# A new opening block, and theta and phi from four TensorE passes a tile in an attention and whitening kernel

**Trace summary.** The page is one execution under the profiler, slowest core; times in us unless marked ns, Lnnn a source line. Parts: engine busy times, 40 slices in busy tenths (PEclk is TensorE's granted clock), DMA queues, the critical chain, the costliest instruction groups (busy, mean ns, idle before and its releaser), DMA issues. The chain is left out here.

```text
span 2586.0 us, 36924 instructions
## 1 busy us (share of the span) xinstructions
PE 2509.3 (97%) x11256; PEld 1891.9 (73%) x11256; DVE 1963.2 (76%) x2621; ACT 1710.3 (66%) x2966; POOL 1367.8 (53%) x1159
## 2 busy tenths in 40 slices
PE   5999999999999999999999999999999998999998
PEld 3677777777777777777777777777777776888887
DVE  7678787878787878787878787877787774666665
ACT  4676767676767677676767676767676761555555
POOL 3466666666666666666666666656665551111111
PEclk8999999999999999999999999999999999999999
DMA  2354545454545454444545445454544444899995
GB/s 89 116 139 111 145 114 142 115 142 122 140 124 140 123 133 130 123 131 123 131 127 129 135 123 141 115 149 115 139 125 117 107 124 169 314 358 355 355 357 209
DMA packets 192316, 406.97 MB, mean 157 GB/s; under 512 B 89360, under 2 KB 93840, under 8 KB 192144
## 3 DMA queue, kind: packets, MB, share of 16 engines
q1 hardware_dynamic: 155424, 271.20, 33.1%
q0 software_dynamic: 36720, 133.71, 20.2%
HBM read 201.66 MB, written 134.22 MB: 130 GB/s over the span
## 5 line engine op out<-in xcount | busy, mean ns | idle before, releaser
L665 ACT ACTIVATE e_val<-ps_st 128x512 f32<-128x512 f32 x1024 | 594.4, 596 | 366.6 <-PE ps_st L533 364.9
L657 ACT ACTIVATE dump<-ps_scores,neg_max 128x1024 bf16<-128x1024 f32 x512 | 570.1, 1113 | 253.1 <-DVE neg_max L785 250.5
L785 DVE TENSOR_REDUCE neg_max<-ps_scores 128x1 fp32r<-128x1024 f32 x512 | 624.2, 1220 | 106.6 <-PE ps_scores L496 105.5
L941 POOL TENSOR_TENSOR e_lo<-e_val,e_hi 128x512 fp32r<-128x512 f32 x256 | 329.8, 1288 | 396.3 <-ACT e_hi L674 248.6
L562 PE MATMUL ps_oy<-e_val,g_val 128*128 128x512 f32 x1024 | 524.2, 593 | 0.0
L533 PE MATMUL ps_st<-theta,phi 97*128 97x512 f32 x1024 | 470.5, 460 | 8.3 <-PEq L977 3.7
L496 PE MATMUL ps_scores<-phi,theta 96*128 96x512 f32 x1024 | 389.5, 462 | 18.7 <-DVE g_pool L753 12.4
L936 POOL CAST e_hi<-e_val 128x512 fp32r<-128x512 f32 x384 | 263.7, 687 | 255.9 <-ACT e_val L665 146.5
L953 POOL TENSOR_TENSOR y_split<-y_val,y_split 128x1024 fp32r<-128x1024 f32 x127 | 310.9, 2448 | 90.1 <-DVE y_split L840 90.1
L923 POOL TENSOR_TENSOR x_lo<-x_raw,x_hi 128x1024 fp32r<-128x1024 f32 x126 | 313.6, 2489 | 84.8 <-ACT x_hi L632 84.8
L496 PEld LDWEIGHTS ps_scores<-phi,theta 96*128 96x128 f32 x1024 | 190.5, 192 | 161.8 <-issue 124.3
(11 more groups left out here) (183 smaller groups left out, 4775.5 us busy)
## 6 DMA issues: line engine op xcount, KB each, us to landing
x_raw<-in_xT SPq DMA_DIRECT2D x128, 512.0 KB, 5.3
x_nat<-in_xN SPq DMA_DIRECT2D x128, 512.0 KB, 5.1
y_sum<-y_val POOLq DMA_DIRECT2D x127, 512.0 KB, 5.5
y_spill<-y_val SPq DMA_DIRECT2D x127, 512.0 KB, 3.4
theta<-y_spill SPq DMA_DIRECT2D x64, 512.0 KB, 6.4
y_split<-y_spill SPq DMA_DIRECT2D x64, 512.0 KB, 6.4
out<-y_val POOLq DMA_DIRECT2D x64, 512.0 KB, 6.0
out<-x_nat POOLq DMA_DIRECT2D x64, 512.0 KB, 6.0
```

Source lines behind the costliest of these rows:

```text
L657: act.activation(dump[:, k % 2, :], half_of("chunk", k), ACT.Exp, bias=neg_max[:, t % TURNS, j:j + 1].bitcast(F32), accum_out=total[:, t % ...
L665: act.activation(e_val[:, q % RING, :], ps_st[:, q % 2, :], ACT.Exp).then_inc(s_e, 1)
L785: dve.tensor_reduce(neg_max[:, t % TURNS, j:j + 1], half_of("chunk", k), AX.X, ALU.max, negate=True).then_inc(s_max, 1)
L941: pool.tensor_tensor(e_lo[:, splits(q) % SPLIT_RING, :], e_val[:, q % RING, :], e_hi[:, splits(q) % SPLIT_RING, :].bitcast(F32), ALU.subtr ...
```

**Timings so far.**

| what | value |
|---|---|
| median of 3 runs | 2589.08 us (2588.06 to 2593.29) |
| profiled execution, own time | 2587.64 us |
| profiled execution, span | 2586.0 us |
| busy over the span: TensorE, VectorE, ScalarE, GpSimd | 97%, 76%, 66%, 53% |
| first projection pass; first score product of the stream | 13.95 us; 67.55 us |
| VectorE, rest of theta from ps_scores (L761), mean of one | 683 ns |
| VectorE, row maximum of a chunk (L785), mean of one | 1220 ns |
| VectorE, rest of an exponential (L806), mean of one | 962 ns |
| ScalarE, rounded theta from ps_scores (L637), mean of one | 578 ns |
| ScalarE, exponential and sum of a chunk (L657), mean of one, and its read of the sum | 1113 ns, 194 ns |

**Computes.**

```python
theta = x @ w_theta                      # 4096 x 32 an image
phi   = maxpool2x2(x @ w_phi)            # 1024 x 32
g     = maxpool2x2(x @ w_g)              # 1024 x 128
attn  = softmax(theta @ phi.T)           # 4096 x 1024
y     = sigma * ((attn @ g) @ w_out) + x
# whitening over all 16 images: mean m and covariance of y, L = cholesky(...)
out   = (inv(L) @ (y - m)) * gamma + beta
```

**Patch.** The first block and the opening stream become one block of their own. It loads all tiles of image 0 early, into rooms that are still unused, waits for fewer loads before its first pass, copies phi with ScalarE instead of a DMA, and works its 10 chunks (LEAD was 9) in four areas of PSUM instead of two. The barrier that cleared the semaphores between the two streams is gone.

In the stream the weights of a 256-channel projection are packed in 128 columns: theta, phi, rest of theta, rest of phi. Two passes over the rounded x use all 128 columns, two over the rest of x use the first 64: four passes in place of six. ScalarE copies the lower 64 rows out of PSUM, VectorE adds them to the upper 64, and theta and phi are formed from the sum in SBUF; the third copy of theta is made by a DMA. The step tables are new: where projections, moments, the turning of g, and the x and phi work stand, which steps of a tile split the exponentials, and which engine forms halves and rests. The g passes now follow in the same step as the theta and phi passes. The diff, cut to its core:

```diff
-    LEAD = 9
+    LEAD = 10
 
 
     CHUNK_STEPS = range(0, STEPS, STEPS // CHUNKS)
-    PROJ_STEPS = (1, 7, 11, 17, 21, 27, 31, 37)
-    MOMENT_STEPS = (15, 29, 43, 59)
-    TURN_STEP = 51
-    XHI_STEPS = (4, 10, 13, 19, 28, 29, 34, 42)
-    PHI_STEPS = (6, 12, 18, 19, 24, 33, 40, 42)
-    SPLIT = (1, 4, 6, 7)
-    REST_ON_VECTOR = (1, 4)
-    HALF_ON_SCALAR = (6,)
+    PROJ_STEPS = (1, 5, 11, 19, 21, 23, 33, 37)
+    MOMENT_STEPS = (15, 29, 43, 61)
+    TURN_STEP = 55
+    XHI_STEPS = (5, 10, 18, 21, 27, 32, 34, 42)
+    STACK_STEPS = (5, 9, 16, 21, 23, 29, 37, 41)
+    SPLIT = (0, 2, 4, 6)
+    REST_ON_VECTOR = (4,)
+    HALF_ON_SCALAR = (4, 6)
...
-        w_tp_hi = sb("w_tp_hi", [P, CC, P], F32R)
-        w_tp_lo = sb("w_tp_lo", [P, CC, P], F32R)
+        w_tp = sb("w_tp", [P, CC, P], F32R)
...
+        tp_val = sb("tp_val", [P, 2, NT])
...
+            areas = [ps_st[:, :, :].rearrange("p a n -> p (a n)"), ps_oy[:, :, :].rearrange("p a n -> p (a n)"),
+                     ps_scores[:, 0, :], ps_scores[:, 1, :]]
+            order = [0, 1, None] + list(range(2, LEAD))
+            area_of = {k: areas[n % 4] for n, k in enumerate(order)}
...
+                    load_x(0)
+                    for dst, src in ((w_t, w_theta), (w_p, w_phi)):
+                        sp.dma_start(dst[:, :, :], src.rearrange("(a p) d -> p a d", p=P)).then_inc(o_w, 16)
+                    sp.dma_start(w_gs[:, :, :], w_g.rearrange("(a p) d -> p a d", p=P)).then_inc(o_wg, 16)
+                    for k in range(1, TILES):
+                        load_x(k)
...
+                def _(pe):
+                    def project(k):
+                        slot, acc2 = k % 2, ps_scores[:, k % 2, :]
+                        acc, acc_g = acc2[:, 0:NT], acc2[:, NT:2 * NT]
+                        if k >= 2:
+                            pe.wait_ge(o_thlo, k - 1)
+                            pe.wait_ge(o_gpool, k - 1)
+                        else:
+                            pe.wait_ge(o_wlo, 4)
+                        pe.wait_ge(o_xhi, k + 1)
+                        for cc in range(CC):
+                            pe.matmul(acc, w3_hi[:, cc, :], x_hi[:, slot, cc, :], start=(cc == 0), stop=False)
+                            pe.matmul(acc, w3_lo[:, cc, :], x_hi[:, slot, cc, :], start=False, stop=False)
+                        if k == 0:
+                            pe.wait_ge(o_wlo, 5)
+                        for cc in range(CC):
+                            pe.matmul(acc_g, w_g_hi[:, cc, :], x_hi[:, slot, cc, :], start=(cc == 0), stop=False)
+                            pe.matmul(acc_g, w_g_lo[:, cc, :], x_hi[:, slot, cc, :], start=False, stop=False)
+                        if k == 0:
+                            pe.wait_ge(o_first_lo, 1)
+                        else:
+                            pe.wait_ge(o_xlo, k)
+                        for cc in range(CC):
+                            last = pe.matmul(acc, w3_hi[:, cc, :], x_lo[:, slot, cc, :], start=False,
+                                             stop=(cc == CC - 1))
+                        last.then_inc(o_tp, 1)
+                        for cc in range(CC):
+                            last = pe.matmul(acc_g, w_g_hi[:, cc, :], x_lo[:, slot, cc, :], start=False,
+                                             stop=(cc == CC - 1))
+                        last.then_inc(o_g, 1)
...
+                    for k in range(TILES):
+                        project(k)
+                    pe.wait_ge(o_thlo, TILES)
+                    for n, k in enumerate(order):
+                        before = order[n - 4] if n >= 4 else None
+                        if n >= 4 and before is None:
+                            pe.wait_ge(o_gval, 1)
+                        elif n >= 4:
+                            pe.wait_ge(o_z, before + 1)
+                        if k is None:
+                            turn_g()
+                        else:
+                            scores(k)
...
+                    def phi_hi(k):
+                        act.wait_ge(o_phipool, k + 1)
+                        act.copy(phi[0:DA, 0, pool_cols(k)], first_pool[:, pool_cols(k)]).then_inc(o_phihi, 1)
+                        act.copy(phi[DA:2 * DA, 0, pool_cols(k)], first_pool[:, pool_cols(k)]).then_inc(o_phi2, 1)
...
+                    dve.memset(y_split[:, Y_RING - 2, :, :].bitcast(F32), 0.0).then_inc(o_const, 1)
...
+                        if k == 3:
+                            for n, raw in enumerate((w_t, w_p)):
+                                dve.tensor_copy(w_tp[:, :, n * DA:(n + 1) * DA], raw[:, :, :]).then_inc(o_packed, 1)
+                            for n, raw in enumerate((w_t, w_p)):
+                                dve.wait_ge(o_packed, n + 1)
+                                dve.tensor_tensor(w_tp[:, :, (n + 2) * DA:(n + 3) * DA], raw[:, :, :],
+                                                  w_tp[:, :, n * DA:(n + 1) * DA].bitcast(F32), ALU.subtract
+                                                  ).then_inc(o_packed, 1)
...
+                    for k in range(LEAD):
+                        t, j = divmod(k, NC)
+                        dve.wait_ge(o_scores, k + 1)
+                        dve.tensor_reduce(neg_max[:, t % TURNS, j:j + 1], area_of[k], AX.X, ALU.max,
+                                          negate=True).then_inc(o_max, 1)
...
+                    def third_theta(k):
+                        buf, place = which(k)
+                        cols = slice(place * NT, (place + 1) * NT)
+                        sp.wait_ge(s_th_hi, k + 1)
+                        sp.dma_start(theta[2 * DA:3 * DA, buf, cols].bitcast(F32),
+                                     theta[0:DA, buf, cols].bitcast(F32)).then_inc(s_copied[buf], 16)
...
-                    if opening:
-                        for k in range(4, TILES + 2):
-                            load_xt(k)
-                        for k in range(TILES):
-                            second_phi(k)
-                        sp.wait_ge(s_phi2[0], 16 * TILES)
-                        for t in range(2):
-                            turn_max(t)
-                        for t in range(2):
-                            sp.wait_ge(s_row[t], 16 * NC)
-                        return
                     for t in range(3):
                         load_xn(t)
                     for q in range(last_q):
                         t, b = divmod(q, MB)
-                        if b == 7 and t + 2 < rows:
+                        if b == 6 and t + 2 < rows:
...
-                            pe.wait_ge(s_th_lo, k + 1)
+                            pe.wait_ge(s_sum, k + 1)
...
-                        for cc in range(CC):
-                            pe.matmul(acc, w_tp_hi[:, cc, :], x_hi[:, slot, cc, :], start=(cc == 0), stop=False)
-                            pe.matmul(acc, w_tp_lo[:, cc, :], x_hi[:, slot, cc, :], start=False, stop=False)
+                        pe.matmul(acc, w_tp[:, 0, :], x_hi[:, slot, 0, :], start=True, stop=False)
                         if k >= 2:
                             pe.wait_ge(s_xlo, k - 1)
                         for cc in range(CC):
-                            last = pe.matmul(acc, w_tp_hi[:, cc, :], x_lo[:, slot, cc, :],
-                                             start=False, stop=(cc == CC - 1))
+                            pe.matmul(acc[0:2 * DA, :], w_tp[:, cc, 0:2 * DA], x_lo[:, slot, cc, :],
+                                      start=False, stop=False)
+                        last = pe.matmul(acc, w_tp[:, 1, :], x_hi[:, slot, 1, :], start=False, stop=True)
...
-                        if due(q - 1, "project") is not None:
-                            item_rest(at_step[q - 1][0])
                         if q in at_step and q > 0:
                             item(at_step[q][0])
+                            if at_step[q][1] == "project":
+                                item_rest(at_step[q][0])
...
+                    def rest_tp(k):
+                        act.wait_ge(s_tp, k + 1)
+                        if k >= 2:
+                            act.wait_ge(s_sum, k - 1)
+                        act.copy(tp_val[2 * DA:, k % 2, :], half_of("project", k)[2 * DA:, 0:NT]).then_inc(s_tprest, 1)
+
                     def theta_hi(k):
                         buf, place = which(k)
-                        act.wait_ge(s_tp, k + 1)
-                        act.copy(theta[0:SHIFT, buf, place * NT:(place + 1) * NT],
-                                 half_of("project", k)[0:SHIFT, 0:NT]).then_inc(s_th_hi, 1)
+                        act.wait_ge(s_sum, k + 1)
+                        act.copy(theta[0:DA, buf, place * NT:(place + 1) * NT],
+                                 tp_val[0:DA, k % 2, :]).then_inc(s_th_hi, 1)
...
+                    def sum_tp(k):
+                        dve.wait_ge(s_tprest, k + 1)
+                        if k >= 2:
+                            dve.wait_ge(s_phipool, k - 1)
```

(151 more changed lines are left out.)

294 lines of the change are left out of this document (177 added, 117 removed).

**Estimate beforehand.** The prediction took TensorE to bound the stream. Saved passes 55, less idle time 5 and the opening 13 us sum to 73 us, so 2589 - 73 = 2516 us, range 2492 to 2542.

**Outcome.** New time over old: 1.0038, so close to no change.

The changed kernel takes 2598.59 us (median of 7 runs, 2596.78 to 2601.71); the kernel before takes 2588.06 us in the same comparison (7 runs). The ratio is 1.0038, with a 95% interval of 1.0027 to 1.0050: slower by 0.4%, or 10.5 us, where 73 us of gain were forecast.

The account below looks back on a forecast made before the run.

Parts of the forecast that it names:

- 55 us of saved passes: Stream, TensorE: two passes fewer on each of 120 projected tiles, 240 x 0.23 us, come off the end nearly whole.
- 5 us of less idle time: Stream, TensorE: g passes a step earlier return up to 10 us, the chain copy, sum, release could take as much; 5 counted.
- 13 us from the opening: Opening: earlier first pass, faster chunks, cheaper barrier and fewer x waits start the stream near 54 us, not 67.55.
- The added copy: Each projected tile: a copy on ScalarE of about 0.58 us and a sum on VectorE of about 0.68 us.
- What is added lies beside TensorE: Stream: the copy and sum run beside TensorE; VectorE and ScalarE end near 80% busy, so TensorE still bounds.
- The rival: First score product after a projection waits for copy and sum: 100 us lost, 2689 us; held unlikely, chance of slower 0.03.

**Why the prediction was wrong.**

The forecast was 2516 us (2492 to 2542), from 55 us of saved passes, 5 us of less idle time and 13 us from the opening. Measured were 2598.59 us, 10.5 us over the kernel before.

Two causes of about equal size turned the gain into a small loss.

The first, and the one that the forecast turns on, is the sum that the four-pass form puts into VectorE's queue: one of 0.68 us for each of 120 tiles, behind the row maxima. It cost some 36 to 38 us. Until it is done, it holds the half of ps_scores (one of two areas of PSUM) that TensorE's next item needs. In the changed kernel TensorE's waits for it are 48.7 of 1800 us, by the profile's idle times.

The runs show its price. With two passes fewer and nothing added, the kernel before took 2536.88 us, 50.6 us less. With the turning of g put back alone, the changed kernel took 2565.08 us. With the turning put back, the half freed by ScalarE's copy and the sum left out, it took 2526.64 us, 38.4 us less again, though ScalarE's copy and the new step tables were still there. That is about what saved passes and opening can give together: 2536.88 us less the opening's 8.6 us is 2528 us. With the sum present and the turning put back, neither moving projections apart (5.6 us won), nor freeing the half at the copy (13.5 us lost), nor adding earlier (49 us lost) got the time back. In the kernel that frees the half at the copy the sum reads SBUF and takes 0.97 us; leaving it out there brought 52 us. There it works by another path: ScalarE waited 297.2 us for row maxima with the sum and 240.1 without, and its exponentials came late. In the changed kernel ScalarE's waits for maxima were as before (216.4 and 214.3 us), and its trace shows only the hold on the half.

The second cause is g, turned (transposed on TensorE) at step 55 in place of 51. Its rests were ready only when the next image had begun: 1.9 us of waiting at every image's first step, and a fall of TensorE's clock behind it in four images. Putting the turning back alone gave 33.5 us. Without this the changed kernel would have been 23 us faster than the one before, still far from the forecast; with both it is slower.

Point by point:

- "A pass over 512 positions costs 0.23 us, 240 of them give 55 us." Right: an image's passes fell from 126.4 to 122.7 us. Saved alone, they were worth 50.6 us at the end.
- "The added copy takes about 0.58 us and the sum about 0.68 us." Right: 583 and 683 ns.
- "What is added lies beside TensorE; both engines should end near 80% busy, so TensorE still bounds." This step failed. VectorE was 78% busy and ScalarE 77% (389 and 386 of 500 us), about the averages forecast, VectorE even less than before (398), and yet TensorE's waits rose from 5.2 to 10.5 us an image, 80 us over 15 images, some 46 of them not from the late g. A mean of 80% says that an engine does the work in the time, not that it does it when TensorE needs the half. At step 20 of an image the sum was ready to start at 239.1 us and started at 240.56, behind a 1.23 us maximum; TensorE stood still for 1.5 us.
- "The g passes come a step earlier, which could return up to 10 us; I count 5." Wrong in its sign. TensorE's waits for g's pooling, 11.7 of 1800 us before, are gone as forecast, but the waits for the sum that came in their place are four times that. And the new step of the turning has no term in the forecast's sum: it was put at nothing, without a reason, and cost 33.5 us. A look at when g's rests would then be made (step 63 of 64, needed at step 64) would have shown that it was at risk.
- "The stream starts near 54 us, 13 us gained." It starts at 58.97 us, 8.6 us gained: right in kind, too large by 4.6 us. The first pass did start 5 us earlier, but of that only 1.3 us were left at the end of the projections, where TensorE had twice waited for VectorE's rests of theta (3.6 us). The chunks and the turning of g gained 7.8 us, more than the 6 forecast. The pause ahead of the stream did not shrink (4.11 us, before 3.65).
- The rival named a wait for ScalarE's copy and VectorE's sum behind a 1.2 us maximum, and called it unlikely. Of its two parts the wait for the sum behind a maximum is what was measured. Its price was put at 168 us, against some 46 us of added waits that are not from the late g, and the changed kernel's trace has no wait of TensorE for late exponentials among its longer ones. By itself it would have left the kernel faster (2565.08 us); that the outcome fell on this rival's side, slower, took the late g as well, which no part of the forecast had named.

The sum by the measured terms: the saved passes give 50.6 us and the opening 8.6 us; the late g takes 33.5 us. As the kernel came out 10.5 us slower, 36 us are left for what the four-pass form adds, close to the 38.4 us by which leaving out the sum and freeing the half at the copy differed from putting the turning back alone. Those two were not parted in the form in which the sum reads PSUM, so ScalarE's late copy may have a share in the 38 us.

**What to carry to other kernels.**

Where an engine's queue runs in order, price an added operation by what stands ahead of it at that step, and by what it holds, not by the mean busy time of its engine: 0.68 us of work on an engine 78% busy took back some 36 to 38 of the 51 us that two TensorE passes a tile gave. To learn what saved passes are worth, leave them out of the old kernel first, with nothing added. When a table moves one item, look for the step at which its result is first needed: here a move by four steps cost 33.5 us.

**What the runs showed of the hardware.**

Small VectorE operations between two SBUF operands took far longer at times. The rest of phi, 32x128, has a mean of 320 ns before and 778 ns after (200 to 2000 us). Of the 110 in the changed kernel, the 55 that started while no GpSimd operation ran took 0.28 us each; the 55 others took 0.58 us or more, 1.27 us on average. Timeline of VectorE, changed kernel:

```profile
249.43 2.38 DVE L968 TENSOR_TENSOR phi<-phi_pool,phi 32x128 fp32r<-32x128 f32 x1
```

GpSimd at the same time:

```profile
248.83 2.84 POOL L1141 TENSOR_TENSOR y_split<-y_val,y_split 128x1024 fp32r<-128x1024 f32 x1 [2.12 <-DVE y_split L1040]
```

VectorE's ends at 251.81, just after GpSimd's at 251.67, as if it had stood still until then. The sum did the same when it was made to read both operands from SBUF: 0.69 us on average where no GpSimd operation ran at its start, 1.07 us where one did, 971 ns in all, against 683 with one operand in PSUM. The Trainium skill, page "SBUF — State Buffer", section "SBUF: two separate sides", says that a VectorE operation with two SBUF inputs and a GpSimd operation that reads SBUF take the shared ports in turn, each for its whole length. Both operations agree with it.
